# A ring of eight places for finished expert blocks, and all gathers ahead of the first store

## The chip, the cores and the metric

The kernel runs on one core of a Trainium2 chip. The metric is the device time of one execution in microseconds (us), and of several executions the median. The profile shows one further execution, in which the hardware profiler recorded every instruction and every DMA.

## The reference, cut to what matters

The function is one layer of a small language model tower over 4 x 512 = 2048 tokens of width 128: an embedding lookup, a recurrent layer with a gate (added to the embeddings), and then a feed-forward layer with eight experts, of which each token uses one, beside a shared feed-forward part.

```
xf = layernorm(h).reshape(-1, 128)                       # 2048 tokens
logits = xf @ gate_w.T
wts, idx = top_k(logits, 1); wts = softmax(wts)          # one expert each, weight 1
h_e = silu(xf @ w1[e].T) * (xf @ w3[e].T)                # inner width 512
y = h_e @ w2[e].T  for the token's own e
y = y + gelu(xf @ sw1.T) @ sw2.T                         # shared part
out = h + y
```

Only the last of these steps, the experts' part, is touched here.

## The kernel before, in words

Five engines run their own lists of instructions, written out by hand, and meet at semaphores. SP and POOL issue DMAs, PE multiplies, ACT and DVE work on what PE leaves in PSUM.

**Up to the experts.** The first 95 us gather the embedding rows (line 389), run the recurrence, normalize, and write the 2048 normalized rows to a DRAM tensor `x_rows` (line 374). The gate then gives each token its expert. The tokens are sorted into blocks of 128 that belong to one expert each: there are 16 tiles of tokens, and at most 16 + 8 - 1 = 23 blocks (`BLOCKS`), since each expert can leave one block partly filled. For the inputs at hand 20 blocks hold all tokens (a flag `few_blocks` says whether 20, `FEW`, are enough; the rest of the loop is written twice, once for each case). DVE computes `row_in`, the row of `x_rows` for each place of each block (line 1200), and `row_of`, the row of the output. The shared part (lines 571 to 634, DVE lines 1136 and 1145) runs on PE, ACT and DVE until 109 us, and SP stores its result with the residual in `out` (line 377).

**The blocks.** For block k, POOL gathers 128 rows of `x_rows` by an indirect DMA (line 428, `take_block`; the program calls the places for blocks 0 to 3 `xblk`, and those for the others, which lie in the memory of a weight tensor no longer needed, `w_sb`). PE turns the block (line 660), ACT and DVE split it into two half-precision parts (lines 858 and 1229). In step k of the loop PE then multiplies by the expert's w1 and w3 (line 690, six matmuls), ACT applies silu (line 867), DVE multiplies the two (line 1244); one step later PE turns the product (line 703) and ACT and DVE split it (lines 874 and 1257); two steps later PE multiplies by w2 (line 715, eight matmuls), and DVE puts the result together (line 1252) and writes it into one of the places `out_blk` (line 1270). POOL then adds the place to the rows of `out` by an indirect DMA with an addition (line 435, `add_block`).

**What orders it.** Steps follow each other on each engine in the order of k. There are `RING` = 4 places `out_blk`. From block 4 on, DVE waits at line 1269 until the store of block k - 4 has landed before line 1270 writes to its place. PE's w2 product of the next block waits for line 1270 (line 709), as both use one PSUM bank. POOL's list is: gathers 0 to 15 (`AHEAD`), gather k only once gather k - 2 has landed (`IN_FLIGHT`); before gather 12 (`DRAIN_AT`) it waits for gather 11 and drains the engine; then it waits for `experts_ready`, loads the flag, and waits for SP's four stores of the shared part and for `row_of`; then stores and gathers alternate (store 0, gather 16, store 1, gather 17 and so on until gather 19), and stores follow alone. The first 15 stores (`sure`) are ahead of the branch on the flag, the others behind it. At the end POOL waits for the last store of each place.

The memory behind the places is a part of the w1 tensor: the columns from 1024 on for `out_blk`, those from 2048 on for gathered blocks. In between, another tensor (`lane_hot`) used the columns to 2048, which nothing reads any more after 95 us.

Of the kernel before, what the change touches and what calls it, by code (L numbers as in the profile page):

```python
# [70 lines left out]
FIRST, SECOND = slice(0, 4), slice(4, 6)  # L71
ROOT_BIAS = 127 << 22
BLOCKS = TILES + EXPERTS - 1
RING = 4
LAST_NORMS = 2
SLOTS = 20
AHEAD = 16
IN_FLIGHT = 2
BESIDE = 4
DRAIN_AT = 12  # L80
FEW = BLOCKS // RING * RING
X_SCALE = 2.0 ** 8
EPS = 1e-5
TOL = 2.0 ** -18
# [40 lines left out]
def build(nc, tok, consts, places, emb, sq, bg, bo, gate, w1, w3, w2, sw1, sw2, out, x_rows):  # L125
    with ExitStack() as ctx:
# [3 lines left out]
        def sem(name):  # L130
            return ctx.enter_context(nc.semaphore(name))
# [121 lines left out]
        def xblk(k):  # L253

            v = k % SLOTS
            return xblk_beside[:, v, :] if v < BESIDE else xblk_under[:, v - BESIDE, :]
# [6 lines left out]
                            for i in range(2))  # L263
        out_blk = [w1_sb[:, 2 * INNER + i * P:2 * INNER + (i + 1) * P] for i in range(RING)]

# [36 lines left out]
        xblk_in = [sem(f"xblk_in{k}") for k in range(BLOCKS)]  # L302
        out_stored = [sem(f"out_stored{i}") for i in range(RING)]
        blk_turned, xt_high, xt_ready, h_done, silu_ready, prod_ready = (
# [6 lines left out]
        def pipelined(eng, body, lag):  # L311

            eng.wait_ge(experts_ready, 1)
            few = eng.value_load(few_blocks[0:1, 0:1], min_val=0, max_val=1)
            for k in range(FEW - 2):
                body(k, k % RING, k, BLOCKS)
            for is_few, end in ((0, BLOCKS), (1, FEW)):
                with eng.If(few == is_few):
                    for k in range(FEW - 2, end + lag):
                        body(k, k % RING, k, end)  # L320

        def pair_tiles(n):

            t = (FIRST_TILE + 2 * n) % TILES
            return (t, t + 1)
# [11 lines left out]
        def ring_count(k, v):  # L337

            return (k - v) * (16 // RING) + 16

# [40 lines left out]
        @block.gpsimd  # L381
        def _(pool):
            pool.memset(pow_probe[:], 1.0).then_inc(probe_set, 1)
            pool.wait_ge(probe_set, 1)
            pool.tensor_tensor(pow_probe[:], pow_probe[:], pow_probe[:], ALU.pow)
            pool.wait_ge(tok_in, 16)

            def take(t, landed):
                pool.indirect_dma_start(out=emb_rows[:, t, :], out_offset=None, in_=emb,  # L389
                                        in_offset=bass.IndirectOffsetOnAxis(ap=tok_sb[:, t:t + 1], axis=0),  # L390
                                        ).then_inc(landed, 16)

            for n in range(PAIRS):
                first, second = pair_tiles(n)
                take(first, gathered[n])
                take(second, gathered[n] if n < PAIRS - 1 else gathered_last)

            def late_root(k, ts):
                pool.wait_ge(var_ready, k + 1)
                pool.tensor_tensor(rstd[:, ts], vareps[:, ts], cst[:, C_POW:C_POW + ts.stop - ts.start], ALU.pow  # L400
                                   ).then_inc(rstd_ready, 1)

            pool.wait_ge(small_in, 80)
            for k, ts in enumerate(late_roots):
                late_root(k, ts)

            pool.wait_ge(norm_ready, 2 * OWN_ROOTS)
            pool.wait_ge(late_norm, TILES - 2 * OWN_ROOTS)
            for g in range(GROUPS):
                ts = slice(4 * g, 4 * g + 4)  # L410
                pool.tensor_tensor(emb_rows[:, ts, :], emb_rows[:, ts, :],
                                   bo_sb[:].unsqueeze(1).to_broadcast([P, 4, P]), ALU.add).then_inc(resid_ready, 1)
            for n in range(PAIRS):
                ts = slice(2 * n, 2 * n + 2)
                pool.wait_ge(var2_ready, n + 1)
                pool.tensor_tensor(rstd2[:, ts], vareps2[:, ts], cst[:, C_POW:C_POW + 2], ALU.pow  # L416
                                   ).then_inc(rstd2_ready, 1)
            pool.drain()
            pool.wait_ge(x_stored, 16 * GROUPS)
            pool.wait_ge(w_split, 1)  # L420
            pool.wait_ge(inverse_done, 1)
            pool.wait_ge(index_ready, 1)

            def take_block(k):

                if k >= SLOTS:
                    pool.wait_ge(blk_turned, k - SLOTS + 1)
                pool.indirect_dma_start(out=xblk(k), out_offset=None, in_=x_rows,  # L428
                                        in_offset=bass.IndirectOffsetOnAxis(ap=row_in[:, k:k + 1], axis=0),
                                        ).then_inc(xblk_in[k], 16)  # L430

            def add_block(k):

                pool.wait_ge(outb_ready, k + 1)
                pool.indirect_dma_start(out=out, out_offset=bass.IndirectOffsetOnAxis(ap=row_of[:, k:k + 1], axis=0),  # L435
                                        in_=out_blk[k % RING], in_offset=None, compute_op=ALU.add
                                        ).then_inc(out_stored[k % RING], 16)

            for k in range(AHEAD):
                if k == DRAIN_AT:  # L440
                    pool.wait_ge(xblk_in[k - 1], 16)
                    pool.drain()
                elif k >= IN_FLIGHT:
                    pool.wait_ge(xblk_in[k - IN_FLIGHT], 16)
                take_block(k)
            pool.wait_ge(experts_ready, 1)
            few = pool.value_load(few_blocks[0:1, 0:1], min_val=0, max_val=1)
            pool.wait_ge(base_stored, 16 * GROUPS)
            pool.wait_ge(index_ready, 2)
            sure = FEW - 1 - RING  # L450
            for k in range(sure):
                add_block(k)
                if AHEAD + k < FEW:
                    take_block(AHEAD + k)
            for is_few, end in ((0, BLOCKS), (1, FEW)):
                with pool.If(few == is_few):
                    for k in range(FEW, end):
                        take_block(k)
                    for k in range(sure, end):
                        add_block(k)  # L460
                    for v in range(RING):
                        pool.wait_ge(out_stored[v], 16 * len(range(v, end, RING)))
# [848 lines left out]
```

## Time and profile before

| what | us |
| --- | --- |
| median of 3 runs | 182.89 (181.95 to 185.97) |
| the profiled execution, its own time | 177.66 |
| its span, from the first to the last instruction | 175.8 |
| around the span | 1.86 |
| PE busy in the span | 142.1 (81%) |
| DVE busy | 130.4 (74%) |
| ACT busy | 108.5 (62%) |
| POOL busy | 84.3 (48%) |

The times of the rows further on are microseconds from the start of the span. In a timeline the columns are start, length, engine, line, operation, what is written and read, how many instructions are merged into the row, and in brackets how long the engine had been idle and what ended that. An indirect DMA on POOL is shown with the time in which POOL writes its descriptors; the data moves after that, and the time from issue to landing is a row of its own. "POOLq" is POOL's sequencer, which handles waits, drains and loads of a register. The granted clock is given as a share of 2.4 GHz.

### The profile page before, as it was taken

How to read it: one execution, taken by the hardware profiler on the slowest of the kernel's cores; microseconds unless marked ns; L12 is line 12 of the kernel's file. 1: busy time of each engine (PE TensorE's matmuls, PEld its weight loads, DVE VectorE, ACT ScalarE, POOL GpSimd, SP SyncE). 2: the span in 40 equal slices, each digit the busy share in tenths (PEclk: the TensorE clock that was granted, in tenths of full speed). 3: DMA queues.
4: the chain of work that ended last, by engine and by line, in shares of the span. 5: the costliest groups of instructions: out<-in, count | busy, mean ns of one | idle time of the engine just before them, and what ended most of it. 6: DMA issues, size and time to landing. Idle time of an engine off the chain costs nothing.

```text
span 175.8 us, 3322 instructions
## 1 busy us (share of the span) xinstructions
PE 142.1 (81%) x1020; PEld 99.7 (57%) x1020; DVE 130.4 (74%) x396; ACT 108.5 (62%) x250; POOL 84.3 (48%) x78
## 2 busy tenths in 40 slices
PE   0597888888988778885999988999949989999530
PEld 0254666666665556773546967577626656775420
DVE  1478889539799968999689898588746768887710
ACT  2036554999899944768889974666515555664300
POOL 4777778300000001433002788444788788875770
PEclk9999999999999999999999999999978999999955
DMA  4565649992000000111100243311133443443131
GB/s 137 150 203 167 172 133 312 376 412 85 0 4 0 0 6 2 60 60 60 63 0 0 51 144 94 93 45 30 35 45 39 42 44 30 36 42 34 20 30 15
DMA packets 9955, 14.37 MB, mean 82 GB/s; under 512 B 1936, under 2 KB 4624, under 8 KB 9936
## 3 DMA queue, kind: packets, MB, share of 16 engines
q1 hardware_dynamic: 5904, 10.45, 17.6%
q0 software_dynamic: 4032, 3.67, 13.8%
q8 instruction: 11, 0.18, 0.4%
q14 instruction: 8, 0.07, 0.2%
HBM read 10.71 MB, written 3.41 MB: 80 GB/s over the span
## 4 chain that ended last, share of the span: by engine, by line
PE 27%; DVE 21%; DMA 15%; POOL 14%; ACT 10%; issue 9%; POOLq 1%; DVEq 0%
POOL w_sb L428 7%; DMA w_sb<-x_rows,row_in 6%; PE bank L690 6%; ACT attn_out L780 6%; DVE w_hl L1056 5%; PE bank L715 5%; POOL out L435 5%; PE bank L509 4%; DMA xblk<-x_rows,row_in 3%; PE bank L507 3%; DMA emb_rows<-emb,tok_sb 2%; PE bank L703 2%; DVE w_hl L1039 2%; DMA out<-w_sb,row_of 2%; POOL emb_rows L389 2%
## 5 line engine op out<-in xcount | busy, mean ns | idle before, releaser
L435 POOL DMA_INDIRECT out<-w_sb,row_of x20 | 31.3, 1563 | 9.9 <-DVE w_sb L1270 5.8
L690 PE MATMUL bank<-w_hl,xblk_t 128*128 x120 | 30.1, 389 | 1.1 <-issue 0.9
L509 PE MATMUL bank<-states,sq_sb 128*128 128x128 f32 x108 | 25.3, 316 | 5.0
L416 POOL TENSOR_TENSOR rstd<-vareps,cst 128x2 f32<-128x2 f32 x8 | 5.6, 706 | 44.6 <-DVE vareps L908 44.6
L867 ACT ACTIVATE w_sb<-bank,factor 128x512 f32<-128x512 f32 x20 | 13.8, 688 | 19.3 <-PE bank L690 19.3
L428 POOL DMA_INDIRECT w_sb<-x_rows,row_in x16 | 18.8, 1174 | 10.0 <-issue 6.0
L507 PE MATMUL bank<-x_in,sq_sb 128*128 128x128 f32 x108 | 21.7, 281 | 2.2 <-ACT x_in L730 2.2
L509 PEld LDWEIGHTS bank<-states,sq_sb 128*128 128x128 f32 x108 | 16.1, 188 | 12.9 <-ACT states L752 12.2
L715 PE MATMUL bank<-w_hl,w_sb 128*128 x160 | 17.8, 258 | 5.0 <-DVE w_sb L1270 5.0
L752 ACT ACTIVATE states<-bank 128x128 f32<-128x128 f32 x54 | 14.9, 276 | 9.4 <-PE bank L509 9.2
L1244 DVE SCALAR_TENSOR_TENSOR w_sb<-bank,factor,w_sb 128x512 f32<-128x512 f32 x20 | 15.0, 750 | 5.8 <-ACT w_sb L867 4.8
L507 PEld LDWEIGHTS bank<-x_in,sq_sb 128*128 128x128 f32 x108 | 16.9, 191 | 3.8 <-ACT x_in L730 3.5
L690 PEld LDWEIGHTS bank<-w_hl,xblk_t 128*128 128x128 f16 x120 | 11.6, 100 | 12.3 <-issue 2.9
L389 POOL DMA_INDIRECT emb_rows<-emb,tok_sb x16 | 15.4, 961 | 5.9 <-issue 4.6
L715 PEld LDWEIGHTS bank<-w_hl,w_sb 128*128 128x128 f16 x160 | 13.4, 102 | 7.3 <-issue 6.1
L874 ACT ACTIVATE w_sb<-bank 128x512 f16<-128x512 f32 x20 | 11.9, 597 | 4.0 <-PE bank L703 4.0
L1257 DVE TENSOR_TENSOR w_sb<-bank,w_sb 128x512 f16<-128x512 f32 x20 | 13.6, 682 | 0.2 <-ACT w_sb L874 0.2
L634 PE MATMUL bank<-sw_hl,states 128*128 128x128 f16 x128 | 11.4, 219 | 1.0 <-DVE w_sb L1136 0.9
L703 PE MATMUL bank<-cst,w_sb 128*128 128x128 f32 x80 | 12.0, 273 | 0.0
L1252 DVE TENSOR_SCALAR out_part<-bank,factor 128x128 f32<-128x128 f32 x20 | 7.0, 351 | 6.6 <-PE bank L715 6.6
L428 POOL DMA_INDIRECT xblk<-x_rows,row_in x4 | 4.7, 1180 | 14.2 <-DVE row_in L1200 13.0
L571 PE MATMUL bank<-x_ffn,sw_hl 128*128 128x512 f16 x48 | 11.2, 378 | 0.0
(172 smaller groups left out, 301.9 us busy)
## 6 DMA issues: line engine op xcount, KB each, us to landing
w_sb<-w SPq DMA_DIRECT2D x24, 256.0 KB, 5.4
x_rows<-norm SPq DMA_DIRECT2D x4, 256.0 KB, 2.3
out<-attn_out SPq DMA_DIRECT2D x4, 256.0 KB, 2.6
late<-places SPq DMA_DIRECT2D x1, 619.5 KB, 7.2
sw_sb<-sw SPq DMA_DIRECT2D x2, 256.0 KB, 2.8
cst<-consts SPq DMA_DIRECT2D x1, 420.0 KB, 3.5
sq_sb<-sq SPq DMA_DIRECT2D x1, 384.0 KB, 3.9
out<-w_sb,row_of POOLq DMA_INDIRECT x20, 3.3
```

The source lines that it names most:

```text
L389: pool.indirect_dma_start(out=emb_rows[:, t, :], out_offset=None, in_=emb, in_offset=bass.IndirectOffsetOnAxis(ap=tok_sb[:, t:t + 1], axis=0),
L428: pool.indirect_dma_start(out=xblk(k), out_offset=None, in_=x_rows, in_offset=bass.IndirectOffsetOnAxis(ap=row_in[:, k:k + 1], axis=0),).t ...
L435: pool.indirect_dma_start(out=out, out_offset=bass.IndirectOffsetOnAxis(ap=row_of[:, k:k + 1], axis=0), in_=out_blk[k % RING], in_offset=N ...
L507: pe.matmul(by_batch(pre), bt, x_at[:, p, :, PADK - shift:XB - shift], start=True, stop=False)
L509: pe.matmul(pre, at, states[:, i * COLS:(i + 1) * COLS], start=False, stop=True).then_inc(pre_ready, 1)
L690: mm = pe.matmul(hb[:], xblk_t[:, k % 3, b * P:(b + 1) * P], w[:, bass.ds(e * INNER + a * EXPERTS * INNER, INNER)], start=(j == 0), stop=( ...
L703: mm = pe.transpose(turned[1 - u][:, i * P:(i + 1) * P], prod[:, 1 - u, i * P:(i + 1) * P], ident)
L715: mm = pe.matmul(bank[6][:, 0:width], (prod_hi, prod_lo)[a][:, u, i * P:(i + 1) * P], w[:, bass.ds(at_i, width)], start=(i == 0 and a == 0 ...
L752: act.activation(states[:, (i + 1) * COLS:(i + 2) * COLS], bank[i % 2][:, 0:COLS], ACT.Tanh).then_inc(state_ready, 1)
L867: act.activation(silu[:, u, :], bank[u][:], ACT.Silu, scale=silu_in).then_inc(silu_ready, 1)
L1244: dve.scalar_tensor_tensor(out=prod[:, u, :], in0=bank[2 + u][:], scalar=prod_scale, in1=silu[:, u, :], op0=ALU.mult, op1=ALU.mult).then_i ...
L1257: dve.tensor_tensor(prod_lo[:, 1 - u, :], turned[1 - u][:], prod_hi[:, 1 - u, :], ALU.subtract).then_inc(prod_low, 1)
```

## The change

Five things change, in constants and in POOL's list. `RING` becomes 8, so that there are eight places `out_blk`, eight semaphores for their stores and eight registers for the number of a block's expert. `FEW` is written as 20, the value that it had. `IN_FLIGHT` becomes 4, so that gather k waits for gather k - 4. `AHEAD` and the drain before gather 12 go: POOL issues all 20 gathers, then makes the same waits as before, and then the stores without gathers between them. The part of the stores ahead of the branch becomes 13 (`sure` = 20 - 8 + 1), and the drain now stands behind it. (The constant `DRAIN_AT` stays, unused.)

```diff
-RING = 4
+RING = 8
 LAST_NORMS = 2
 SLOTS = 20
-AHEAD = 16
-IN_FLIGHT = 2
+IN_FLIGHT = 4
 BESIDE = 4
 DRAIN_AT = 12
-FEW = BLOCKS // RING * RING
+FEW = 20
...
-            for k in range(AHEAD):
-                if k == DRAIN_AT:
-                    pool.wait_ge(xblk_in[k - 1], 16)
-                    pool.drain()
-                elif k >= IN_FLIGHT:
+            for k in range(FEW):
+                if k >= IN_FLIGHT:
                     pool.wait_ge(xblk_in[k - IN_FLIGHT], 16)
                 take_block(k)
             pool.wait_ge(experts_ready, 1)
             few = pool.value_load(few_blocks[0:1, 0:1], min_val=0, max_val=1)
             pool.wait_ge(base_stored, 16 * GROUPS)
             pool.wait_ge(index_ready, 2)
-            sure = FEW - 1 - RING
+            sure = FEW - RING + 1
             for k in range(sure):
                 add_block(k)
-                if AHEAD + k < FEW:
-                    take_block(AHEAD + k)
+            pool.drain()
             for is_few, end in ((0, BLOCKS), (1, FEW)):
                 with pool.If(few == is_few):
                     for k in range(FEW, end):
```

## Rows read from the trace of the kernel before

**Rows 1.** The page's head.

```profile
span 175.8 us, 3322 instructions
```

**Rows 2.** Chain that ended last: start, length, what; from 118 us to 142 us.

```profile
118.07 1.02 POOLq L442
...
124.86 0.04 POOLq L434
...
138.46 3.31 DMA out<-w_sb,row_of
```

**Rows 3.** Timeline of PE in the expert loop.

```profile
109.79 1.47 PE L690 MATMUL bank<-w_hl,xblk_t 128*128 x6 [0.70 <-issue]
...
125.54 1.46 PE L690 MATMUL bank<-w_hl,xblk_t 128*128 x6
...
129.81 1.46 PE L715 MATMUL bank<-w_hl,w_sb 128*128 x8 [2.26 <-DVE w_sb L1270]
131.06 2.44 PE L690 MATMUL bank<-w_hl,xblk_t 128*128 x6
...
134.54 1.46 PE L690 MATMUL bank<-w_hl,xblk_t 128*128 x6
...
142.47 0.83 PE L715 MATMUL bank<-w_hl,w_sb 128*128 x8 [0.51 <-DVE w_sb L1270]
143.24 1.47 PE L690 MATMUL bank<-w_hl,xblk_t 128*128 x6
...
155.75 1.46 PE L690 MATMUL bank<-w_hl,xblk_t 128*128 x6
```

**Rows 4.** Windows: stretch, length, busy time of five engines, granted clock, DMA share, GB/s.

```profile
129.80:133.00 3.20, 3.19 (x13) 1.74 (x14) 1.92 (x5) 0.42 (x1) 2.59 (x3) 0.50 0.30 41
133.00:158.00 25.00, 24.30 (x184) 16.91 (x183) 20.08 (x47) 14.81 (x30) 20.37 (x15) 1.00 0.41 38
```

**Rows 5.** Timeline of DVE: line 1270 where it waits for a store.

```profile
129.21 0.35 DVE L1270 SCALAR_TENSOR_TENSOR w_sb<-bank,factor,out_part 128x128 f32<-128x128 f32 x1 [2.52 <-DMA out<-w_sb,row_of]
...
138.65 0.35 DVE L1270 SCALAR_TENSOR_TENSOR w_sb<-bank,factor,out_part 128x128 f32<-128x128 f32 x1 [0.45 <-DMA out<-w_sb,row_of]
...
141.87 0.35 DVE L1270 SCALAR_TENSOR_TENSOR w_sb<-bank,factor,out_part 128x128 f32<-128x128 f32 x1 [0.80 <-DMA out<-w_sb,row_of]
```

**Rows 6.** Timeline of POOL: gathers (line 428) and stores (line 435).

```profile
103.90 3.00 POOL L428 DMA_INDIRECT w_sb<-x_rows,row_in  x1 [0.30 <-issue]
...
119.80 0.94 POOL L428 DMA_INDIRECT w_sb<-x_rows,row_in  x1 [3.25 <-issue]
...
124.03 0.94 POOL L428 DMA_INDIRECT w_sb<-x_rows,row_in  x1 [0.30 <-issue]
125.68 1.62 POOL L435 DMA_INDIRECT out<-w_sb,row_of  x1 [0.71 <-issue]
127.61 0.99 POOL L428 DMA_INDIRECT w_sb<-x_rows,row_in  x1 [0.30 <-issue]
...
144.08 1.55 POOL L435 DMA_INDIRECT out<-w_sb,row_of  x1 [0.30 <-issue]
...
169.75 1.55 POOL L435 DMA_INDIRECT out<-w_sb,row_of  x1 [0.93 <-DVE w_sb L1270]
```

**Rows 7.** Line 435, twenty stores: from issue to landing.

```profile
DMA to landing us min/median/max: 3.2/3.3/4.1
```

**Rows 8.** Groups on POOL, 95 to 126 us: busy, mean ns, idle before, what ended it.

```profile
L428 POOL DMA_INDIRECT w_sb<-x_rows,row_in x12 | 14.8, 1236 | 8.7 <-issue 4.8 <-DMA w_sb<-x_rows,row_in 3.4 <-DMA xblk<-x_rows,row_in 0.5
L428 POOL DMA_INDIRECT xblk<-x_rows,row_in x4 | 4.7, 1180 | 14.2 <-DVE row_in L1200 13.0 <-issue 0.6 <-DMA xblk<-x_rows,row_in 0.6
```

**Rows 9.** Line 389, sixteen gathers back to back at the start: issue to landing.

```profile
DMA to landing us min/median/max: 2.5/3.0/4.1
```

**Rows 10.** Line 1136 on DVE: ns min/median/max, first and last start, forms.

```profile
L1136 DVE SCALAR_TENSOR_TENSOR w_sb<-states,factor x6: 730/733/733, 101.4 to 105.3; 128x512 f16<-128x512 f32 x6
L1136 DVE SCALAR_TENSOR_TENSOR w_sb<-x_in,factor,states x4: 744/746/747, 93.1 to 95.3; 128x512 f16<-128x512 f32 x4
```

## Prediction

> **What bounds the kernel now.** I read the page first, then the chain that ended last, then the timelines of PE, DVE and POOL from 93 us on. The span is 175.8 us [rows 1]. The chain is to be read for who owns the path in the expert part: from 95 to 142 us it runs through POOL and the DMAs that POOL issues (with the fixed costs of a drain among them) and it leaves POOL only where a store that started at 138.46 lands 3.31 us later, at 141.77, and DVE goes on [rows 2]. From there on PE's matmuls carry it almost to the end. So the expert loop has two stretches: one in which POOL's list of DMAs sets the pace, and one in which PE does.
>
> The price of the first is read on PE's own timeline. A step of the loop at full pace takes 2.50 us: from 143.24 to 155.75 us five steps, 12.51 us, are without a gap [rows 3], and that stretch shows a granted clock of 1.00 and PE busy 24.30 of 25 us [rows 4]. Step 7 starts at 125.54; step 8 should follow at 128.04. But PE stops for 2.26 us until 129.81, the eight matmuls that then run take 1.46 us (0.83 at 142.47), and step 8's six take 2.44 us (1.46 otherwise): after the idle the granted clock is 0.50, which is 1.2 GHz [rows 3, 4]. Step 9 starts at 134.54, where 130.54 was due: 4.00 us late. Step 12 starts at 143.24, where 138.04 was due: 5.20 us late. Step 17 at 155.75 is 5.21 late, so nothing more is lost or won later.
>
> What ends these waits is one thing. DVE's line 1270 writes block k's result to its place in the ring and waits until the store of block k - 4 has landed: 2.52 us at block 4, 0.45 at block 7, 0.80 at block 8 [rows 5]. Block 0 is stored only at 125.68 us, though DVE finished it at 129.21 - 2.52 - 4 x 2.50 + 0.35 = 117.0 [rows 5], since POOL has sixteen gathers ahead of it; then each of the first four stores alternates with a gather (a store at 125.68, a gather at 127.61) [rows 6]. A store lands 3.3 us after it starts [rows 7].
>
> **The change, part by part.**
>
> *Eight places.* Block k now waits for the store of block k - 8. The first such wait is at block 8, which is due at 129.21 - 2.52 + 4 x 2.50 = 136.7 us [rows 5]. It is met if the first store starts by 136.7 - 3.3 = 133.4 us. Later blocks come every 2.50 us while stores follow each other every 1.85 us (1.55 and a gap of 0.30 [rows 6]), so the margin only grows. The waits go, with PE's idle and the slow clock after it: 5.20 us, taken from the starts of PE's steps and not from the 3.77 us of DVE's waits, as the clock's share lies only there. What is late next is PE itself, which has no gap in a full-pace step. The additional places lie in memory that was free; the number of writes is the same.
>
> *Gathers four under way, drain gone from among them.* POOL today loses 0.6 + 3.4 + 0.5 us before seven gathers that wait for a landing [rows 8], and 3.25 us at the drain (1.02 us of it the drain itself, which ends at 119.09, and 0.70 until the next gather at 119.80) [rows 2, 6]. Each would otherwise stand behind the usual 0.30. With four under way the wait is for a gather started some 5 us earlier, and landings take 2.5 to 4.1 us where sixteen gathers of the same form follow each other unhindered [rows 9], so I take these waits as gone: 4.5 - 7 x 0.30 = 2.4, and 3.25 - 0.30 = 2.95, together 5.4 us. Gather 15 then ends at 124.97 - 5.4 = 119.6. Of itself this gives the time nothing: PE's first step starts at 109.79 after "issue", not after a gather [rows 3], and later blocks lie ready.
>
> *Four more gathers ahead of the first store.* 4 x 1.25 = 5.0 us: the last ends at 124.6, and with the 0.71 us before the first store today [rows 6] this one starts at 125.3 to 125.4, against 125.68. The two edits cancel almost exactly. The waits between, for SP's stores of the shared part among them, are met today already: the idle time there ended with "issue". Bounds: the sixteen gathers took 14.8 + 4.7 us, 4.5 more than 16 x 0.94 [rows 8]; without that stretch it would be 4 us earlier; with two more stretched like the one of 3.00 us [rows 6] 4 us later, 129.5. Both are before 133.4.
>
> *The stores without gathers between them, and the drain behind store 12.* Store 12 starts at 125.4 + 12 x 1.87 = 147.8, while block 12 is ready 0.6 earlier, so POOL has almost caught up. It ends at 149.35. The drain there I take at its price of today, 1.02 + 0.70 us: store 13 at 151.1. Behind the drain stand stores 13 to 19 and nothing else; nobody waits for them but the end, as no block 21 exists here. Store 19 could then start at 151.1 + 6 x 1.86 = 162.3; its block comes at 169.75 - 5.2 = 164.55. Slack 2.25 us, cost nothing. In today's trace the gather before the drain has landed; whether a drain waits for stores under way is not shown. If it does, store 12 lands at 147.8 + 3.3 (4.1 at most) = 151.1 to 151.9 and store 13 starts at 152.8 to 153.6, the last at 164.0 to 164.8: between nothing and 0.25 us. If POOL's hold were free: nothing either, as the blocks lead. I take 0.
>
> *Eight final waits in place of four.* Block 19 uses place 3, so four waits follow the one that ends last. A passed wait on POOL's sequencer took 0.04 us [rows 2]: 0.15 us on the path. Eight expert registers in place of four on PE: the same number of loads, 0. The branch on the number of blocks stands later on POOL, at store 13, in the same slack.
>
> *A rule weighed.* A gather at 103.90 us takes 3.00 us against the usual 0.94 [rows 6]. Just then DVE runs line 1136, whose two operands both lie in SBUF; its instructions take 0.730 to 0.733 us there and 0.744 to 0.747 before any gather started [rows 10], so it is the gather that loses time, not DVE. The Trainium skill, SBUF — State Buffer, "SBUF: two separate sides", says that POOL shares a port pair with DVE, that a DVE instruction with two SBUF inputs holds it whole, and that whoever starts first blocks the other fully. By that rule denser gathers would also hold DVE up, which the rows of line 1136 do not show; and the loop's DVE instructions, which take one of their inputs from PSUM, would leave the gathers alone. The sum is the same by the rule and by the rows; what it would be if the loop did stretch them is the third rival.
>
> **Sum.** -5.20 + 0.15 = -5.05 us: span 170.75, and the profiled execution 177.66 - 5.05 = 172.6 us (its 1.86 us around the span stay). The median of the runs shown is 182.89, 5.23 above the profiled one; what makes that difference no row shows. By subtraction the median becomes 177.84, by ratio 177.7. I take 177.7, 2.8% less than before.
>
> **Rivals.**
>
> 1. *The waits are longer in the timed runs.* The chain through POOL is made of landings, and the three times shown differ by 4 us among themselves. If 2 to 4 of the extra 5.23 us lie in the same waits, they go too: 174 to 176 us. Against it: they may as well lie in the first 95 us, which don't change. 0.12.
>
> 2. *The wait moves to the end.* If the first store starts later than 127.6 us, POOL's slack of 2.25 us is used up, and the end comes with the stores and not with PE. At the upper bound of 129.5 the last store starts at 166.4, the gain is 3.3 - 0.15 us, and 179.7 results. The same comes from a loss of 2 us elsewhere, such as POOL being quicker in timed runs, so that less was lost before: a wait at block 4 shorter by 1.5 us, without the slow clock's 1.7 us, leaves 2 us to win: 181. All of this is within 2%. For it: the price of the first store rests on two large terms that cancel. Against: both bounds are from rows. 0.16.
>
> 3. *The gathers are stretched, and the result is slower.* Place: gathers 7 to 19, issued while the loop runs. If the loop's DVE instructions stretched them as the gather at 103.90 was stretched, and each of these thirteen took 3.00 us in place of 0.94, the first store would start 26.8 us later, at 152; the wait at block 8 would then last until 155.5 in place of 136.7, 18.8 us against 5.2 won, and the median would be some 196. It decides from a first store at 132.8 us, when the stores end later than today. Against it: gathers between 109 and 125 us take 0.94 us with the loop running beside them [rows 6, 8], and stores 1.55. 0.06.
>
> That the change doesn't do what it says is excluded as far as block counts go: 20 was also the value of the old expression, and twenty stores were made.
>
> **How the numbers follow.** The forecast has 0.66. Range: down to 174.0 for the first rival, up to 181.3 for the second; outside lie the third and the tails. About 2% is what a measurement of this kernel tells from no change; that line is at 179.2. Faster: 0.66 + 0.12 = 0.78; within: 0.16; slower: 0.06. The forecast's own range is 176.5 to 179.
>
> **What would show it.** Line 1270 with no wait for a store; PE's steps every 2.50 us from 115.5 to 150.5 with a clock of 1.00 throughout; the first store at 125.4 (121 to 129.5); no gather waiting for a landing, and twenty of them between 95.5 and 125; a gap of about 1.7 us on POOL after the 13th store, with stores that wait for their blocks again from the 17th on; the last store at 164.6. Wrong would be: a first store after 133, a wait of PE beyond 0.5 us in the loop, or a last store that follows its predecessor by 1.86 us, as POOL then sets the end.

## The result, and the profile after

The changed kernel takes 174.09 us (median of 10 runs, 170.68 to 175.21); the kernel before takes 181.07 us by the median of 10 runs, the three shown further up among them. The ratio is 0.955 (95% interval 0.948 to 0.962): 4.5% less, where 2.8% was forecast. (Disturbed runs are left out of the ratio, so it is not the quotient of the medians.) The profiled execution took 171.38 us, with a span of 169.5 us, 6.3 below that of before.

The loop first. Windows of the changed kernel (stretch, length, busy time of PE, PEld, DVE, ACT and POOL, granted clock, DMA share, GB/s):

```profile
127.50:133.00 5.50, 5.50 (x43) 3.99 (x42) 4.65 (x13) 3.57 (x7) 4.59 (x4) 1.00 0.39 35
133.00:158.00 25.00, 24.37 (x186) 17.10 (x185) 21.22 (x49) 14.65 (x28) 17.09 (x12) 1.00 0.34 32
```

The stretch that had PE idle and then at half clock [rows 4] is full and at 1.00. On DVE's line that writes a finished block, now line 1265, no wait for a store is left (the line's summary; where there are waits, they stand between the two lines that end in a colon):

```profile
L1265 DVE SCALAR_TENSOR_TENSOR w_sb<-bank,factor,out_part x20: 340/343/351, 117.5 to 164.4; 128x128 f32<-128x128 f32 x20
its engine sat idle before it (us, times) until:
who waited for it (us, times):
  POOL out L434: 7.4, 9
```

PE's timeline answers to [rows 3]:

```profile
110.66 1.47 PE L685 MATMUL bank<-w_hl,xblk_t 128*128 x6 [0.69 <-issue]
...
128.92 1.46 PE L685 MATMUL bank<-w_hl,xblk_t 128*128 x6
131.42 1.46 PE L685 MATMUL bank<-w_hl,xblk_t 128*128 x6
...
157.28 1.46 PE L685 MATMUL bank<-w_hl,xblk_t 128*128 x6 [0.39 <-issue]
...
163.18 0.83 PE L710 MATMUL bank<-w_hl,w_sb 128*128 x8 [1.02 <-DVE w_sb L1265]
```

The loop starts 0.87 us later than before (110.66 against 109.79), which lies in the first 95 us. As that start varies from execution to execution (up to 116 us in the experiments), times are counted from it from here on: "at 14.4" means 14.4 us after PE's first six matmuls of the loop start. POOL's timeline answers to [rows 6]:

```profile
104.77 3.00 POOL L427 DMA_INDIRECT w_sb<-x_rows,row_in  x1 [0.30 <-issue]
108.08 1.68 POOL L427 DMA_INDIRECT w_sb<-x_rows,row_in  x1 [0.30 <-issue]
110.07 0.94 POOL L427 DMA_INDIRECT w_sb<-x_rows,row_in  x1 [0.30 <-issue]
...
125.04 1.62 POOL L434 DMA_INDIRECT out<-w_sb,row_of  x1 [0.30 <-issue]
...
148.11 1.55 POOL L434 DMA_INDIRECT out<-w_sb,row_of  x1 [0.95 <-DVE w_sb L1265]
153.81 1.55 POOL L434 DMA_INDIRECT out<-w_sb,row_of  x1 [4.16 <-DVE w_sb L1265]
...
161.35 1.55 POOL L434 DMA_INDIRECT out<-w_sb,row_of  x1 [0.42 <-DVE w_sb L1265]
163.21 1.55 POOL L434 DMA_INDIRECT out<-w_sb,row_of  x1 [0.30 <-DVE w_sb L1265]
165.06 1.55 POOL L434 DMA_INDIRECT out<-w_sb,row_of  x1 [0.30 <-DVE w_sb L1265]
```

No gather waits for a landing. The first store is at 14.4, the last at 54.4 (before: 15.9 and 60.0). The gap of 4.16 us ahead of store 13 holds the drain. Its releaser is given as DVE, which had long been done; the summary of the drain's line below shows what it was. The last three stores follow each other by 1.86 us, which the prediction named as a sign that POOL sets the end. But DVE finishes the last three blocks just as far apart:

```profile
160.74 0.34 DVE L1265 SCALAR_TENSOR_TENSOR w_sb<-bank,factor,out_part 128x128 f32<-128x128 f32 x1
162.58 0.35 DVE L1265 SCALAR_TENSOR_TENSOR w_sb<-bank,factor,out_part 128x128 f32<-128x128 f32 x1
164.44 0.35 DVE L1265 SCALAR_TENSOR_TENSOR w_sb<-bank,factor,out_part 128x128 f32<-128x128 f32 x1
```

Block 19 is finished at 164.79, and POOL is free for its store at 164.76: PE's loop and POOL's list end together.

What happens behind the last store is the part that the prediction left out. Every engine's list is closed by an automatic drain. First the line of before, then the two drains of the changed kernel, as the summaries of their lines give them (ns min/median/max, start):

```profile
L126 POOLq DRAIN  x1: 2336/2336/2336, 173.3 to 173.3; - x1
```

```profile
L449 POOLq DRAIN  x1: 4947/4947/4947, 147.9 to 147.9; - x1
```

```profile
L125 POOLq DRAIN  x1: 622/622/622, 168.7 to 168.7; - x1
```

The closing drain fell from 2.34 to 0.62 us. From the start of the last store to the end of the span it is 4.44 us now (169.5 - 165.06) against 6.05 (175.8 - 169.75). So the 6.3 us are: 5.56 in the loop and its stores (59.96 to 54.40), 1.61 behind them, less the 0.87 at the loop's start. From the loop's start the change gives 66.01 - 58.84 = 7.2 us.

### The profile page after: what moved, and what is told of

It reads as the page before. It is cut to its first block and busy times, and to the rows that moved or that the text cites. A ratio compares the mean times of both kernels' runs of the same rounds, so it can differ in the third digit from the quotient of the medians.

```text
span 169.5 us, 3320 instructions
## 1 busy us (share of the span) xinstructions
PE 139.3 (82%) x1020; PEld 99.3 (59%) x1020; DVE 130.4 (77%) x396; ACT 108.1 (64%) x250; POOL 83.2 (49%) x78
## 5 line engine op out<-in xcount | busy, mean ns | idle before, releaser
L685 PE MATMUL bank<-w_hl,xblk_t 128*128 x120 | 29.1, 379 | 1.3 <-issue 1.3
L504 PEld LDWEIGHTS bank<-states,sq_sb 128*128 128x128 f32 x108 | 16.1, 188 | 14.1 <-ACT states L747 13.5
L427 POOL DMA_INDIRECT w_sb<-x_rows,row_in x16 | 18.3, 1145 | 4.9 <-issue 4.9
L710 PE MATMUL bank<-w_hl,w_sb 128*128 x160 | 16.5, 246 | 2.0 <-DVE w_sb L1265 2.0
L1252 DVE TENSOR_TENSOR w_sb<-bank,w_sb 128x512 f16<-128x512 f32 x20 | 13.6, 682 | 0.2 <-ACT w_sb L869 0.2
L629 PE MATMUL bank<-sw_hl,w_sb 128*128 128x128 f16 x64 | 11.0, 219 | 0.0
```

Of the source, the lines that this page charges most:

```text
L504: pe.matmul(pre, at, states[:, i * COLS:(i + 1) * COLS], start=False, stop=True).then_inc(pre_ready, 1)
L629: mm = pe.matmul(bank[2 + g % 2][:, t * P:(t + 1) * P], (act_hi, act_lo)[a][:, g, i, t * P:(t + 1) * P], sw2_hl[:, b, i * P:(i + 1) * P], ...
L685: mm = pe.matmul(hb[:], xblk_t[:, k % 3, b * P:(b + 1) * P], w[:, bass.ds(e * INNER + a * EXPERTS * INNER, INNER)], start=(j == 0), stop=( ...
L710: mm = pe.matmul(bank[6][:, 0:width], (prod_hi, prod_lo)[a][:, u, i * P:(i + 1) * P], w[:, bass.ds(at_i, width)], start=(i == 0 and a == 0 ...
L1252: dve.tensor_tensor(prod_lo[:, 1 - u, :], turned[1 - u][:], prod_hi[:, 1 - u, :], ALU.subtract).then_inc(prod_low, 1)
```

## The experiments

Ten kernels, each a part of the change or the change without a part. The first four were to tell three theories apart: that the ring takes the waits away and POOL's list has no share in it (A), that the last drain got shorter for another reason than the count of DMAs (B), and that the gain is that of POOL's list (C).

**Eight places alone.**

```diff
-RING = 4
+RING = 8
...
-FEW = BLOCKS // RING * RING
+FEW = 20
...
-            sure = FEW - 1 - RING
+            sure = 15
```

> The kernel before with eight places and nothing else of the change (gathers two under way, drain before gather 12, gathers 16 to 19 between the first stores, 15 stores ahead of the branch). Theory A (the ring takes the waits away; POOL's list has no share in the loop; a drain costs about 0.06 us and 0.08 us for each DMA that POOL issued since the drain before it): first store at 125.7 after the start of the span (less or more by what the first 95 us vary), no wait of DVE for a store, PE's steps 8 to 17 every 2.50 us, the last drain 2.3 us as before (28 DMAs since the drain before it), span 169.9 to 170.6, time 0.965 to 0.97 of the kernel before. Theory B (the last drain got shorter because of the ring or of what is under way, not of the count): the last drain falls to 0.6 us here, and the ratio to 0.955. Theory C (the gain is that of POOL's list): the waits stay, the ratio is 0.99 or more.

Measured: ratio 0.985 (0.970 to 0.999). DVE waits for no store and PE's steps are 2.50 us apart, as A has it, but the time hardly falls. POOL's timeline says why:

```profile
124.98 0.95 POOL L428 DMA_INDIRECT w_sb<-x_rows,row_in  x1 [3.40 <-issue]
...
131.39 1.62 POOL L435 DMA_INDIRECT out<-w_sb,row_of  x1 [0.86 <-issue]
133.31 0.99 POOL L428 DMA_INDIRECT w_sb<-x_rows,row_in  x1 [0.30 <-issue]
...
170.23 1.55 POOL L435 DMA_INDIRECT out<-w_sb,row_of  x1 [0.30 <-issue]
172.08 1.55 POOL L435 DMA_INDIRECT out<-w_sb,row_of  x1 [0.30 <-issue]
```

The first store is at 131.39 - 112.97 = 18.4, since nine gathers wait 7.3 us for landings in this execution (seven waited 4.5 us in the trace of before). From there every store follows the one before it by 1.86 us or, with a gather between, by 3.2, up to the last at 59.1. POOL never waits for a block again: the end is POOL's, and most of what the ring gives back in PE's loop is lost behind it. The last drain took 2.34 us, as A said and B did not. A's time failed.

**The new list with four places.**

```diff
-RING = 8
+RING = 4
...
-            sure = FEW - RING + 1
+            sure = 13
```

> The changed kernel with four places in place of eight: POOL's new list alone, with the drain behind store 12. Theory A: first store at 125.0 to 125.5, landing at 128.6, so line 1270 of the kernel before (here its counterpart) waits about 2.0 us at block 4 where 126.7 was due, PE idles about as long, and the granted clock falls to 0.50 after it; no further waits, as stores follow each other every 1.86 us; the last drain 0.6 us. Loss in the loop 3.5 to 3.8 us in place of 5.2, and 1.7 us won at the last drain: ratio about 0.98. Theory C: nearly the whole gain, 0.955 to 0.96, without a wait of DVE.

Measured: ratio 0.963 (0.957 to 0.969). One wait is left on DVE, shorter than A expected, and no low clock follows it:

```profile
127.81 0.35 DVE L1265 SCALAR_TENSOR_TENSOR w_sb<-bank,factor,out_part 128x128 f32<-128x128 f32 x1 [1.01 <-DMA out<-w_sb,row_of]
```

From the loop's start to the end of the span it is 59.7 us, 0.9 above the changed kernel. C comes nearest: with the new list, the ring is worth about 1 us.

**No drain behind store 12.**

```diff
-            pool.drain()
```

> The changed kernel without the drain behind store 12. Theory A: the loop and the stores as in the changed kernel, or a few tenths of a us earlier, as no store waits behind a drain; the last drain has 40 DMAs behind it and takes 0.06 + 40 x 0.08 = 3.3 us in place of 0.62, so span 2.3 to 2.7 us above the changed kernel's, ratio to the kernel before 0.968 to 0.972. Theory B: the last drain stays at 0.6 us and the ratio at 0.955 or just under.

Measured: ratio 0.973 (0.966 to 0.980), last store at 54.6, the same as in the changed kernel within 0.2, and behind it:

```profile
L125 POOLq DRAIN  x1: 3332/3332/3332, 169.2 to 169.2; - x1
```

3.33 us with 40 DMAs since the drain before, as A said (3.3). B falls.

**Only the drain moved, in the kernel before.**

```diff
-                if k == DRAIN_AT:
-                    pool.wait_ge(xblk_in[k - 1], 16)
-                    pool.drain()
-                elif k >= IN_FLIGHT:
+                if k >= IN_FLIGHT:
...
-            sure = FEW - 1 - RING
+            sure = 13
...
+            pool.drain()
```

> The kernel before with only the drain moved from before gather 12 to behind store 12, as in the change (with it 13 stores stand ahead of the branch); four places, gathers two under way, gathers 16 to 19 between the first stores. Theory A: first store 2.95 us earlier, at 122.7, landing at 126.0, before block 4 is due at 126.7; so no wait at block 4, but waits of about 0.7 us at each of blocks 6, 7 and 8, as the first stores come every 3.2 us with gathers between them; loss in the loop about 2 us in place of 5.2 and no low clock; the last drain 0.6 us. Span about 171, ratio 0.97 to 0.975. If the ring is needed for the gain (a stricter form of A): 0.985 or more. Theory B: no shorter last drain, ratio 0.98 to 0.985.

Measured: ratio 0.982 (0.975 to 0.988). First store at 14.0 (13.98; ten gathers wait for landings, 6.6 us). DVE's line shows five short waits, at blocks 4 to 8, and no long one (A had them at 6, 7 and 8 alone, and a ratio of 0.97 to 0.975):

```profile
L1268 DVE SCALAR_TENSOR_TENSOR w_sb<-bank,factor,out_part x20: 339/342/352, 119.0 to 169.2; 128x128 f32<-128x128 f32 x20
its engine sat idle before it (us, times) until:
  DMA out<-w_sb,row_of: 3.6, 5
```

The closing drain took 0.62 us. But the last store is at 58.5, behind a row of stores without a gap: again the end is POOL's.

So a fourth theory took A's place. **Theory D**: POOL's 40 DMAs and one drain are a chain of their own. The kernel ends with the longer of two: PE's loop, whose last block can be stored at 54.4, or this chain, whose length is the gathers (1.25 us each and what they wait for landings), the stores (1.86 us each) and the drain. DVE's waits are a third price, paid when a store is late and places are few. The next four runs put numbers to it.

**Two gathers under way in the changed kernel.**

```diff
-IN_FLIGHT = 4
+IN_FLIGHT = 2
```

> The changed kernel with gathers two under way in place of four; eight places, all gathers first, drain behind store 12. All times from the start of PE's first step of the loop. Theory D (POOL's list of 40 DMAs and a drain is a chain of its own; the kernel ends with the longer of PE's loop, whose last block is ready for its store at 54.4 us, and this chain): the gathers lose 2.4 to 4.6 us to landings, first store at 17 to 19 in place of 14.4, no wait of DVE for a store, store 13 at 45 to 47.3, then back to back to the last at 56.0 to 58.5, which is 1.6 to 4.1 us later than in the changed kernel: ratio to the kernel before 0.965 to 0.978. Theory A of the first experiments (the waits go by the ring, POOL's list has slack): as the changed kernel, 0.955.

Measured: ratio 0.978 (0.965 to 0.992). The groups on POOL (busy, mean ns, idle before, what ended it) show the waits, and the timeline where they end up:

```profile
L427 POOL DMA_INDIRECT w_sb<-x_rows,row_in x16 | 18.4, 1148 | 8.9 <-DMA w_sb<-x_rows,row_in 6.6 <-issue 1.5 <-DMA xblk<-x_rows,row_in 0.8
```

```profile
129.82 1.62 POOL L434 DMA_INDIRECT out<-w_sb,row_of  x1 [0.38 <-issue]
...
152.18 1.55 POOL L434 DMA_INDIRECT out<-w_sb,row_of  x1 [0.30 <-issue]
159.28 1.55 POOL L434 DMA_INDIRECT out<-w_sb,row_of  x1 [5.55 <-issue]
161.13 1.55 POOL L434 DMA_INDIRECT out<-w_sb,row_of  x1 [0.30 <-DVE w_sb L1265]
```

The loop started at 110.59. First store at 19.2 (17 to 19 expected), store 13 at 48.7 (45 to 47.3 expected; the gap with the drain is 1.4 us longer than in the other runs, which stays unexplained), the last at 59.8 (56.0 to 58.5 expected). PE's loop is not delayed by anything. A would have had no change. The loss is 5.5 us (64.31 to the end of the span against 58.84): 4.1 us lie within what D expected, and the other 1.4 us are those at the drain.

**Gathers back between the first stores, in the changed kernel.**

```diff
-            for k in range(FEW):
+            for k in range(16):
...
                 add_block(k)
+                if 16 + k < FEW:
+                    take_block(16 + k)
```

> The changed kernel with gathers 16 to 19 back between the first four stores; eight places, four under way, drain behind store 12. Theory D: first store 5 us earlier, at 9.4 us after PE's first step, the first four stores 3.2 us apart, stores wait for their blocks from about store 9 to 12, no wait of DVE, last store at 54.4 as in the changed kernel; the same time, 0.95 to 0.96. If putting all gathers ahead of the first store has a share of its own: slower than the changed kernel by more than 1%.

Measured: ratio 0.958 (0.940 to 0.975). First store at 9.3, store 4 at 22.1, last store at 54.9. Where the four gathers stand makes no difference that these runs resolve.

**Eight places and the drain moved, the rest as before.** The kernel with the drain alone moved, and `RING = 8`.

> The kernel before with eight places and the drain moved behind store 12: gathers two under way and 16 to 19 between the first stores. It differs from the run with the drain alone moved only in the ring. Theory D: no wait of DVE, PE's steps every 2.50 us, but the end is POOL's: first store at 14 us after PE's first step, store 4 at 26.8, store 12 at 41.7, store 13 at 47.2, last store at 58.3 (58.5 with four places), so the ring gives nothing here: ratio 0.975 to 0.985, equal to the run with the drain alone moved within 0.7%. Theory A: the five waits go, and with them 2 to 3 us: 0.965 or less.

Measured: ratio 0.980 (0.967 to 0.994), first store at 13.6, last at 58.0, no wait of DVE. The same as with four places (0.982): five waits of DVE, 3.6 us of them, cost nothing, as POOL is later.

**Four places, four under way, the drain moved.** The sixth kernel with `RING = 4` and `sure = 13`.

> The changed kernel with four places and gathers 16 to 19 between the first four stores: of the change only four under way and the moved drain are left. Theory D: first store at 9.4 us after PE's first step, landing at 12.6, and block 4 is due at 16.8; store k lands at 12.6 + 3.2 k, block k + 4 is due at 16.8 + 2.5 k, so no wait at any block; last store at 54.4: the whole gain without the ring, 0.95 to 0.96. If the ring is needed for the gain: waits of DVE, 0.965 or more.

Measured: ratio 0.951 (0.940 to 0.961). No wait of DVE with four places:

```profile
L1267 DVE SCALAR_TENSOR_TENSOR w_sb<-bank,factor,out_part x20: 342/342/351, 117.2 to 164.7; 128x128 f32<-128x128 f32 x20
its engine sat idle before it (us, times) until:
who waited for it (us, times):
```

```profile
110.34 1.47 PE L687 MATMUL bank<-w_hl,xblk_t 128*128 x6 [0.69 <-issue]
```

```profile
119.75 1.62 POOL L434 DMA_INDIRECT out<-w_sb,row_of  x1 [0.30 <-issue]
121.67 0.99 POOL L427 DMA_INDIRECT w_sb<-x_rows,row_in  x1 [0.31 <-issue]
122.97 1.59 POOL L434 DMA_INDIRECT out<-w_sb,row_of  x1 [0.30 <-issue]
...
147.79 1.55 POOL L434 DMA_INDIRECT out<-w_sb,row_of  x1 [0.66 <-DVE w_sb L1267]
...
165.32 1.55 POOL L434 DMA_INDIRECT out<-w_sb,row_of  x1 [0.87 <-DVE w_sb L1267]
```

The first store is at 9.4, as D had it, and the last two waits show that the end is PE's. The whole gain is there without the ring and with the gathers where they were.

Two more runs leave the drain where it was.

**Four under way alone**, `IN_FLIGHT = 4` in the kernel before:

> The kernel before with gathers four under way in place of two and nothing else: four places, drain before gather 12, gathers 16 to 19 between the first stores. Theory D, times from the start of PE's first step: first store at 13.5 (15.9 before), landing at 16.7 where block 4 is due at 16.9, so no long wait and no low clock in the loop; waits of about 0.7 us at blocks 5 to 8, as the first stores come every 3.2 us, and a loss in the loop of about 2 us in place of 5.2; last store at 56 to 57 in place of 60.0; the last drain 2.34 us as before (28 DMAs). From PE's first step to the end of the span 62 to 63 us in place of 66.0, ratio about 0.98. Rival (the single edits give nothing without each other): 0.99 or more.

Measured: ratio 0.969 (0.957 to 0.981; about 0.98 expected). First store at 12.2 (13.5 expected), two waits of DVE (0.84 and 1.58 us, at blocks 7 and 8; the expectation had four of 0.7), last store at 56.9, from the loop's start to the end 63.2 us.

**Four under way and eight places**, the drain in its old place:

> The kernel before with eight places and gathers four under way; drain still before gather 12, gathers 16 to 19 between the first stores. Theory D, times from the start of PE's first step: first store at about 13.5, no wait of DVE, stores wait for their blocks at the end, last store at 54.0 to 54.6 as in the changed kernel; the last drain 2.34 us in place of 0.62, so 60.4 us from PE's first step to the end of the span against 58.8 in the changed kernel and 66.0 before: ratio 0.962 to 0.97. Rival (the place of the drain matters in the loop, not at the end): last store after 56.

Measured: ratio 0.961 (0.947 to 0.975), no wait of DVE, last store at 54.4, closing drain 2.34 us, 60.7 us from the loop's start to the end. With four under way and the drain in its old place, the ring is worth 2.5 us (60.7 against 63.2). The drain's old place costs its time at the end alone.

All of them in one table (us from the start of PE's first step; "drain" is the closing one):

| kernel | first store | last store | drain | end of span | ratio |
| --- | --- | --- | --- | --- | --- |
| before | 15.9 | 60.0 | 2.34 | 66.0 | 1 |
| 8 places | 18.4 | 59.1 | 2.34 | 65.4 | 0.985 |
| 4 under way | 12.2 | 56.9 | 2.34 | 63.2 | 0.969 |
| drain moved | 14.0 | 58.5 | 0.62 | 62.8 | 0.982 |
| drain moved, 8 places | 13.6 | 58.0 | 0.62 | 62.5 | 0.980 |
| 4 under way, 8 places | 12.4 | 54.4 | 2.34 | 60.7 | 0.961 |
| 4 under way, drain moved | 9.4 | 55.0 | 0.62 | 59.3 | 0.951 |
| the same, 8 places | 9.3 | 54.9 | 0.62 | 59.4 | 0.958 |
| the change with 4 places | 14.4 | 55.3 | 0.62 | 59.7 | 0.963 |
| the change with 2 under way | 19.2 | 59.8 | 0.62 | 64.3 | 0.978 |
| the change without a drain | 14.3 | 54.6 | 3.33 | 61.9 | 0.973 |
| the change | 14.4 | 54.4 | 0.62 | 58.8 | 0.955 |

The ratios have half widths of 0.6 to 1.8%, so neighbours in the table are told apart by their traces and not by them. The kernel with four places, four under way and the moved drain is as fast as the change and simpler; whether it is faster is not settled.

## Why the prediction was right and where it failed

**Right: what was lost, and what was there after.** The waits of line 1270, PE's idle and the half clock were priced at 5.20 us from PE's starts, and the loop gave back 5.56: the rest is PE's last product, 0.83 us in place of 1.46, less 0.27 us at the branch ahead of step 19. The shorter last product is not the change's doing. The first line is that of before, the second that of the changed kernel without a drain, in which the loop has no wait either and the last product takes 1.46 us all the same:

```profile
167.25 1.46 PE L715 MATMUL bank<-w_hl,w_sb 128*128 x8 [1.02 <-DVE w_sb L1270]
```

```profile
162.97 1.46 PE L709 MATMUL bank<-w_hl,w_sb 128*128 x8 [1.02 <-DVE w_sb L1264]
```

PE's steps and the gathers without waits came as written. The first store came at 125.04 with 125.4 forecast, which is 1.2 us earlier counted from the loop's start. The gap ahead of store 13 was forecast at 1.7 us and is 4.16, and a wait for a block came again at the 18th store, not at the 17th.

**Failed: "of itself this gives the time nothing".** This was said of four gathers under way and of the drain taken from among them, because no block was waited for. The experiments show the contrary: two under way in place of four cost 5.5 us in the changed kernel (with the unexplained 1.4 us), and four under way alone are worth 2.8 us against the trace of the kernel before. The ring alone gave 0.6 us in its trace, in which the gathers waited 2.75 us longer for landings than in that of before.

The mistake was to ask of a gather only who waits for its rows. Behind it in POOL's list stand twenty stores, and the last of them is the end. In the kernel before, stores without any wait would have ended at 15.9 + 40.7 = 56.6 (40.7 us from first to last is what the run with eight places alone shows), beyond PE's 54.4. So the ring by itself could take 3.4 us from the last store's 60.0, not the 5.20 that the prediction gave it. With four under way the first store is at 12.2, and the same row of stores would end at 52.9, ahead of PE. This could be worked out from the rows: a store spacing of 3.2 us for four stores and 1.86 for fifteen.

The sum "two large terms cancel", 5.4 us won and 5.0 spent, holds for the first store alone. The four moved gathers were not added to POOL's list, they left the stretch of the stores, where they had taken 4 x 1.3 us. And of the 5.4 us, the drain's share of 2.95 comes back among the stores: with eight places, first to last store take 40.7 us with the drain in its old place and 44.4 with the drain moved. For the last store, the waits for landings are what is won.

**Failed: the drain's price.** It was taken as 1.72 us wherever it stands, and the closing drain was not in the sum. This is the term that the sum lacked. The drain's cost goes by the number of DMAs that POOL has issued since the drain before: 0.62 us after 7, 1.02 after 12, 2.34 after 28, 3.33 after 40, which is 0.08 us for each. (All of these DMAs move 128 rows, so the runs do not tell whether DMAs or rows count.) Taking the drain to store 12 leaves 7 for the closing one in place of 28, and 1.72 us at the very end go. Of this the sum had nothing, though the trace of before already held the prices after 12 and 28. In its new place the drain stands behind 33 DMAs: from the end of store 12's hold on POOL (149.66) to the drain's end (147.87 + 4.95 = 152.82) it is 3.16 us, store 13 comes at 153.81, and of the slack of 2.25 us 0.12 is left (store 17 waits 0.42 us for its block in place of 0.30). That a drain first waits for stores under way to land and then takes its time, which was left open, is not borne out: store 12, landing 3.2 us or more after 148.11, would have left 1.5 us at most for a drain that takes 2.3 us after 28 DMAs. Whether it waits for them while its time runs stays open, as does the run with two under way, where it ended 4.55 us after store 12's hold.

The Trainium skill, VectorE: DVE Perf Modes, "The DRAIN you can't avoid", says that the drains that the runtime puts into a program's preamble and postamble take about 12 ns on all five engines. No run here shows that the drain which closes POOL's list is one of these; it took 622 to 3332 ns, and its price is taken from the rows.

**The other terms.** Eight final waits: from the start of the last store to the start of the closing drain it was 173.27 - 169.75 = 3.52 us, now 168.65 - 165.06 = 3.59; 0.07 us, with 0.15 forecast. The first rival, waits that are longer in the timed runs, got its number (174 to 176) by chance and not by its mechanism: seven more runs of the kernel before brought its median down by 1.8 us, and the other 1.8 us are about the 1.72 of the closing drain. The second rival, an end that comes with POOL's stores, is what decides in five of the kernels above; in the changed one POOL's list and PE's loop end together. The third, gathers stretched by DVE in the loop, did not occur: all of them take 0.94 us there, and the three around 105 us take 1.38, 3.00 and 1.68 us next to line 1131 (1136 before) in this kernel too.

The size follows: forecast -5.05 us, measured -6.3 in the profiled executions. 5.05 + 1.72 for the closing drain, 0.36 more in the loop and 0.08 for the final waits, less the 0.87 us by which the loop started later, make 6.34.

## What to carry to other kernels

An engine that issues DMAs has a chain of its own, and whoever moves one of its waits should follow everything behind it in its list up to the end, not only the consumer of the transfer that waits. Edits to one chain are not to be priced one by one. Counted from the loop's start to the end, the ring is worth 2.5 us with four gathers under way and the drain in its old place, 0.9 with the new list and nothing clear of the executions' spread with the drain moved: it can only win what POOL's list leaves to PE's loop. Four under way are what brings POOL's list down to PE's loop. And a drain is to be put where its engine has slack and shortly ahead of the end, as the one that closes the program then has little left to do.

## What the runs showed of the hardware

A drain on POOL cost about 0.08 us for each indirect DMA issued since the drain before, from 0.62 us after 7 to 3.33 after 40, though the closing drain starts only when every store has landed. An earlier drain in the trace of before, behind the sixteen gathers of the embedding rows, fits this too:

```profile
L418 POOLq DRAIN  x1: 2219/2219/2219, 81.7 to 81.7; - x1
```

```profile
81.69 0.79 POOL L416 TENSOR_TENSOR rstd<-vareps,cst 128x2 f32<-128x2 f32 x1 [0.98 <-DVE vareps L908]
```

It ended about 1.4 us after POOL's operation ahead of it, and some 60 us after the last of these gathers was issued; sixteen times 0.08 us are 1.3.

Twenty gathers of 128 rows were issued without a single wait for a landing with four under way, 1.25 us apart where DVE left them alone; their landing took 2.5 to 4.1 us, against 2.4 to 4.2 with two under way in the kernel before. Keeping only two under way cost 4.5 to 7.9 us of waits in the executions profiled, and a different amount each time.
